# Indirect gathers of source rows, with and without an index bound, in a graph network on one core

### What does this kernel compute?

```python
def L0(x, src, dst, theta_w, theta_b, phi_w, phi_b):
    x_src = x[src]
    x_dst = x[dst]
    e = relu((x_dst - x_src) @ theta_w.T + theta_b + x_src @ phi_w.T + phi_b)
    out = segment_max(e, dst, num_segments=x.shape[0])
    return where(isfinite(out), out, 0.0)

def L1(x, edge_ft, norm, ..., src, dst):
    loop_msg = ccorr(x, loop_rel) @ w_loop
    msg = ccorr(x[src], edge_ft) @ w_in
    agg = segment_sum(msg, dst, num_segments=n_nodes) * norm
    h = agg + w_bias + loop_msg
    return tanh(batchnorm(h))

x = layernorm(x + L0(x, src, dst, ...))
x = layernorm(x + L1(x, edge_attr, deg ** -0.5, ..., src, dst))
```

### Which lines change?

The source gathers of two stages call a new helper, which passes neither `bounds_check` nor `oob_is_err=False`. The register that held the bound is no longer set in these two stages. The gathers by node (`max_rows`, `agg_rows`) stay on the old helper. Data, sizes, order and waits are as they were.

```diff
                     bounds_check=bound, oob_is_err=False).then_inc(done[w.slot(4)], 16)
+
+        def gather_sources(table, dest, w, done):
+
+            for j in range(J):
+                nc.gpsimd.indirect_dma_start(
+                    out=dest[:, w.slot(4), j, :], out_offset=None, in_=table,
+                    in_offset=bass.IndirectOffsetOnAxis(ap=src_cols[:, w.t * J + j:w.t * J + j + 1], axis=0)
+                    ).then_inc(done[w.slot(4)], 16)
...
-                b_x = nc.gpsimd.to_reg(N - 1)
-
                 def gather_src(w):
                     need(pool, a_xt, (w.t - 3) * C)
-                    gather(x, b_x, xs, src_cols, w, a_src)
+                    gather_sources(x, xs, w, a_src)
...
-                b_x1 = nc.gpsimd.to_reg(N - 1)
-
                 def gather_nodes(w):
                     need(pool, b_xt, w.t - 3)
-                    gather(x1, b_x1, xs, src_cols, w, b_xs)
+                    gather_sources(x1, xs, w, b_xs)
```

### What did one profiled run look like?

The page is one execution under the profiler, slowest core; times in us unless marked ns, Lnnn a source line. Parts: engine busy times, 40 slices in busy tenths (PEclk is TensorE's granted clock), DMA queues, the critical chain, the costliest instruction groups (busy, mean ns, idle before and its releaser), DMA issues. The chain is left out here.

```text
span 2196.6 us, 37043 instructions
## 1 busy us (share of the span) xinstructions
PE 1800.8 (82%) x9434; PEld 1379.4 (63%) x9434; DVE 1751.9 (80%) x4085; ACT 1287.3 (59%) x2255; POOL 1446.5 (66%) x1481
## 2 busy tenths in 40 slices
PE   4999988889988985999999979989989984555553
PEld 3777767777777773555555547777777773444443
DVE  5999986778787874888888866666666766888887
ACT  2566645788787874233333324444444446999998
POOL 4777746777777775877777737777777771333333
PEclk9999989999999997999999989999999995555555
DMA  3666665877777775566676637666666556999997
GB/s 89 199 209 202 210 224 174 255 234 245 231 229 219 235 222 190 184 200 206 199 210 197 205 143 236 221 217 207 204 205 202 192 192 252 400 403 400 400 401 307
DMA packets 196037, 513.43 MB, mean 234 GB/s; under 512 B 42430, under 2 KB 67036, under 8 KB 195994
## 3 DMA queue, kind: packets, MB, share of 16 engines
q1 hardware_dynamic: 84110, 232.18, 33.8%
q10 hardware_dynamic: 55436, 193.28, 22.4%
q0 software_dynamic: 56448, 87.51, 14.1%
HBM read 387.04 MB, written 192.50 MB: 264 GB/s over the span
## 5 line engine op out<-in xcount | busy, mean ns | idle before, releaser
L481 POOL DMA_INDIRECT ag<-agg_rows,ptr x392 | 392.9, 1002 | 148.0 <-issue 114.3
L481 POOL DMA_INDIRECT mg<-max_rows,ptr x392 | 391.1, 998 | 148.3 <-issue 113.4
L852 PE MATMUL p_ps_a<-w_dst,p_xt_sb 128*128 128x256 f32 x1568 | 365.6, 387 | 31.6 <-ACT p_xt_sb L873 31.5
L1232 PE MATMUL q_ps_h<-q_xt,w_h 128*128 128x512 f32 x1176 | 324.3, 411 | 55.7 <-DVE an L1313 55.6
L852 PEld LDWEIGHTS p_ps_a<-w_dst,p_xt_sb 128*128 128x128 f32 x1568 | 295.7, 194 | 75.3 <-ACT p_xt_sb L873 32.0
L515 PE MATMUL ps_y<-ident,th 128*128 128x128 f32 (+1 forms) x784 | 190.1, 423 | 166.8 <-ACT th L1395 135.0
L515 PEld LDWEIGHTS ps_y<-ident,th 128*128 128x128 f32 (+1 forms) x784 | 152.2, 221 | 204.6 <-DVE r_res L1442 184.5
L1232 PEld LDWEIGHTS q_ps_h<-q_xt,w_h 128*128 128x128 f32 x1176 | 208.9, 191 | 105.0 <-issue 67.9
L481 POOL DMA_INDIRECT xs<-in_x,src_cols x196 | 220.5, 1125 | 80.0 <-issue 80.0
L481 POOL DMA_INDIRECT b_xs_sb<-x,src_cols x196 | 196.5, 1003 | 67.0 <-issue 47.9
L1313 DVE TENSOR_SCALAR an<-ag,norm_node 128x256 f32<-128x256 f32 x392 | 120.0, 367 | 143.9 <-DMA ag<-agg_rows,ptr 143.9
(11 more groups left out here) (140 smaller groups left out, 3728.4 us busy)
## 6 DMA issues: line engine op xcount, KB each, us to landing
x_ring<-x SPq DMA_DIRECT2D x194, 512.0 KB, 5.8
p_x<-in_x SPq DMA_DIRECT2D x97, 512.0 KB, 4.6
x<-yo ACTq DMA_DIRECT2D x97, 512.0 KB
out<-r_yo ACTq DMA_DIRECT2D x97, 512.0 KB, 6.4
h_t<-hs ACTq DMA_DIRECT2D x73, 512.0 KB, 3.0
ht<-h_t SPq DMA_DIRECT2D x73, 512.0 KB, 7.2
max_rows<-rows ACTq DMA_DIRECT2D x49, 512.0 KB, 4.3
agg_rows<-b_rows_sb ACTq DMA_DIRECT2D x49, 512.0 KB, 5.3
```

Source lines behind the costliest of these rows:

```text
L481: nc.gpsimd.indirect_dma_start(out=dest[:, w.slot(4), j, :], out_offset=None, in_=table, in_offset=bass.IndirectOffsetOnAxis(ap=cols[:, w. ...
L852: mm = nc.tensor.matmul(ps_a[0:n, w.slot(2), j, :], xt[:, w.slot(2), c, j * P:j * P + n], w_dst[:, c, :], start=(c == 0), stop=(c == C - 1))
L1232: nc.tensor.matmul(part(ps_h[:, s, :, :], m, n), w_h[kw][:, c, m * P:(m + 1) * P], part(xt[kx][:, s, :, :], c, n), start=(k + c == 0), sto ...
```

### How fast was the old version?

| | us |
|---|---|
| median of 3 (range) | 2196.83 (2196.03 to 2198.96) |
| the profiled execution: time | 2198.75 |
| the profiled execution: span | 2196.6 |
| edge stage, first to last gather | 22.3 to 301.3 |
| convolution stage, first to last gather | 860.1 to 1256.1 |

### Did it help?

Run time stayed within half a per cent, up by 0.44%.

| | before | after |
|---|---|---|
| median, us | 2196.43 (2195.35 to 2198.96) | 2205.95 (2203.91 to 2211.49) |
| span of the profiled execution, us | 2196.6 | 2204.6 |
| gathers by node of the first layer, first issue, us | 335.0 | 342.8 |

The ratio after to before is 1.0044, with a 95% interval of 1.0031 to 1.0057: slower by 9.5 us.

What follows compares the result with a forecast made beforehand. The prediction took VectorE, nearly level with TensorE and GpSimd, to bound the edge stage and TensorE the convolution stage. A gain of 0 to 2 us in the edge stage and nothing in the convolution gave 2196 us, range 2188 to 2216 us.

Steps and rivals of the forecast that it cites:

- The check of the bound costs little: Source gathers of both stages: rows the bound skips save nothing, so gathers stay within some 50 ns of before.
- The convolution stage neither gains nor loses: Convolution stage: TensorE is always busy, so quicker gathers only lengthen the folds' wait; slower ones hide up to about 0.2 us.
- A quicker gather takes away TensorE's wait for gathered rows in the edge stage: Edge stage: TensorE's 27 waits for gathered rows, 9.6 us in 180 us, would go, yet VectorE has no idle time.
- A quicker gather could only gain where VectorE and GpSimd stretch each other: Edge stage: at most 0.1 us in a tile, 5 us over 49 tiles; likeliest gain 0 to 2 us.
- The other side: Edge stage: a path 0.1 us longer without a bound, 196 x 0.1 = 20 us, none in the convolution, 2216 us.

### Why was the prediction wrong?

**Main cause.** The kernel became slower by 9.5 us (ratio 1.0044) because in the edge stage the quicker gathers settle into another rhythm against VectorE, which has no idle time there. Each tile of VectorE takes 5.99 us in place of 5.70 in the steady rhythm (5.74 on the mean from 60 to 300 us before, where three tiles took 6.0 to 6.2). VectorE builds each tile's one-hot rows with four comparisons of 392 columns (`hot_q`) and four of 128 (`hot_p`). A `hot_q` that no gather disturbs takes 0.33 us to the start of the next instruction. Before, one of the four takes 0.37 us, because a gather ends inside it. After, two of them take 0.43 and 0.53 us, because a gather ends later inside each. That makes the block of eight 2.38 us in place of 2.13, and the two scans behind it take 0.04 us more.

With the bound left out in the edge stage alone the ratio was 1.0042, and in the convolution stage alone 0.9998. With the comparisons reading from PSUM, which halved their rate, VectorE's block no longer depends on the gathers: 3.15 us in each tile and 6.71 to 6.72 us for the tile with either form, at ratios of 1.0183 and 1.0188. So the unbounded gather does not stretch VectorE wherever it falls: the stretch needs comparisons at doubled rate between SBUF operands.

GpSimd needs the same time for a tile as VectorE in both kernels: four gathers of 1.13 us on the mean and 0.30 us ahead of each before, 1.19 and 0.30 us after, 5.74 and 5.99 us in all. Each engine holds the other up, and from 60 to 300 us neither waits for more than 0.2 us in all for anything else that the profile shows. No run separates which of the two is the first to fall behind. In the kernels with PSUM GpSimd waited for free buffers, so they leave this open.

**The sum.** The block of the third tile starts at 45.57 us before and 45.85 after, that of the last tile at 314.01 and 324.90. So by there the loss is 10.9 us, nearly all of it 44 steady tiles at 0.25 us, 11 us. Behind the last block 3.1 us come back: VectorE waits there for TensorE 0.40, 1.86 and 2.86 us before and 2.01 us in all after. The next stage starts 7.8 us later (335.0 to 342.8), and the profiled spans differ by 8.0 us. The rest of the 9.5 us is below what one profile of each kernel can place.

**How the rhythms differ.** A gather that starts inside a scan of VectorE is held, and ends a fixed time after VectorE's next instruction starts. With the bound that is 0.89 us (start 72.78, end 74.02, next scan at 73.13), and without it 0.83 us (start 86.75, end 88.69, next instruction at 87.86; and 58.68, 60.08, 59.25 with the comparisons in PSUM). Before, the gather starts 0.35 us ahead of the second scan and loses 0.24 us. After, it starts 0.07 us behind that scan's start, and has to sit out all of it: 1.94 us. It and its successor then end inside the block of comparisons. The kernel before has this too in some tiles, as its timeline shows (start us, duration us, engine, line, operation), first GpSimd:

```profile
95.75 1.94 POOL L481 DMA_INDIRECT xs<-in_x,src_cols  x1 [0.30 <-issue]
97.99 0.99 POOL L481 DMA_INDIRECT xs<-in_x,src_cols  x1 [0.30 <-issue]
```

and VectorE:

```profile
97.98 0.40 DVE L712 TENSOR_SCALAR hot_q<-iota_q,dst_q 128x392 bf16<-128x392 f32 x1
...
98.50 0.65 DVE L712 TENSOR_SCALAR hot_q<-iota_q,dst_q 128x392 bf16<-128x392 f32 x1
99.07 0.27 DVE L714 TENSOR_SCALAR hot_p<-iota_p,dst_p 128x128 bf16<-128x128 f32 x1
...
104.12 0.41 DVE L712 TENSOR_SCALAR hot_q<-iota_q,dst_q 128x392 bf16<-128x392 f32 x1
```

There a comparison takes 0.57 us to its successor, in place of 0.33, and the tile 104.12 - 97.98 = 6.14 us. The bounded gathers do the same harm in the wrong place; before, most tiles were in a good one. All but one of the `hot_q` from 60 to 300 us of the kernels before and after, sorted by where a gather ends inside them, show that the place decides, with either form of the gather:

| a gather ends, us behind the start of the hot_q | hot_q to its successor, us | gathers |
|---|---|---|
| none ends inside | 0.33 on the mean | bounded 124 times, unbounded 81 times |
| 0.21 to 0.23 | 0.37 to 0.38 | bounded, 33 times |
| 0.29 to 0.31 | 0.44 to 0.45 | bounded, 5 times |
| 0.31 to 0.33 | 0.43 | unbounded, 40 times |
| 0.41 to 0.43 | 0.53 | unbounded, 40 times |
| 0.48 to 0.49 | 0.57 | bounded, 4 times |

With the comparisons reading from PSUM it was 0.53 us wherever a gather ended, from 0.05 to 0.53 us behind the start. So where a gather ends sets VectorE's loss. That it is the 0.05 us in the spacing that moves the ends from one place to the other is argued, and no run shows it. Kernels with unbounded gathers and a memset of one or of 64 columns between them kept the spacing of 1.25 to 1.27 us, and with it the slow tile (5.99 and 6.02 us, ratios 1.0032 and 1.0043). A memset of 256 columns ahead of each gather overshot the spacing of bounded gathers (1.43 us and more in place of 1.30) and stretched the comparisons itself (ratio 1.0133). Unbounded gathers in the good place were never run.

What holds a gather that starts in a scan is read from the times above and was not tried alone. The Trainium skill, SBUF — State Buffer, section "Who interferes with whom", says that a VectorE instruction with two SBUF inputs contends with GpSimd instructions that read SBUF, and one in a two-port mode with any GpSimd instruction. By that rule both the scans (inputs `caps` and `bt` in SBUF) and the comparisons collide with gathers, and the trace agrees: up to 1.94 us for a gather that starts in a scan, and 0.10 and 0.20 us on two comparisons. The same section says that the second to start is shut out for the whole instruction; here the measurement shows less, comparisons that lost 0.04 to 0.24 us to gathers of 0.95 to 1.94 us, and in the kernel after one that starts together with a gather and loses nothing (both start at 88.99, and the next comparison at 89.32).

Point by point:

- *The check of the bound costs little; gathers within some 50 ns of before.* Right for the gather by itself: the median went from 1.00 to 0.95 us in both stages. Not for what it takes in the edge stage with its holds: there the mean rose from 1.13 to 1.19 us.
- *The convolution stage neither gains nor loses.* Right: with that stage's bound left out alone the ratio was 0.9998, and the folds behind the gathers waited 41.1 us for TensorE between 900 and 1240 us in place of 28.9.
- *A quicker gather takes away TensorE's wait for gathered rows in the edge stage.* Wrong: 9.6 us in 27 waits became 14.0 us in 30 from 120 to 300 us. One gather of each four is now held to 1.94 us; that this is what delays the rows was not tried alone.
- *A quicker gather could only gain where VectorE and GpSimd stretch each other, 0.1 us in a tile at most, and likeliest is a gain of 0 to 2 us.* This is the step that failed. The collisions stood in the sum as a gain (5 us over 49 tiles at most) or as nothing, and never as a loss, and no reason was given for that sign. The rows of the kernel before showed gathers of up to 1.94 us beside a minimum of 0.994, so collisions were in sight. Moving the gathers changed where they collide, and VectorE lost 0.25 us in each tile, 11 us over 44 tiles.
- *The other side: issuing without a bound takes a path 0.1 us longer.* The time went to that side, not on that way: the gather became 0.05 us shorter. The measured 2206 us lies inside 2188 to 2216 us only because of this term, which didn't come true; that is luck.

### What carries over to other kernels?

Where GpSimd and VectorE wait for nothing but each other, as in this edge stage, a change of 0.05 us in one instruction can move the rhythm in which they meet, and cost more than it saves. Look at one tile of both timelines and ask where each GpSimd instruction begins and ends against VectorE's scans and doubled-rate comparisons, not only how long it is. Look at the mean of a gather beside its median: the median fell by 0.05 us here while the mean rose by 0.06. A busy share of 100% can hide such losses: VectorE was busy for 60 of 60 us (180 to 240 us) in both kernels, and only its number of instructions (126 and 122) told of the slower tile.

### What did the runs show of the hardware?

- Issuing an indirect gather of 128 rows takes 0.942 us at least without a bound and 0.994 with one.
- A gather that starts in a scan with two SBUF operands was stretched from 0.95 to as much as 1.94 us, and ended 0.83 us after VectorE's next instruction started (0.89 us with a bound).
- A doubled-rate comparison of 392 columns in which a gather ends takes longer the later it ends there: 0.37 us at 0.22 us, 0.43 at 0.32, 0.53 at 0.42, and 0.33 with none. Reading from PSUM it takes 0.53 us in every place.
- The comparisons kept their rate with 393 and 129 columns: 2.13 us for the block, as with 392 and 128. The Trainium skill, VectorE: DVE Perf Modes, section "Mode 2×_2P — use both read ports for one tensor", asks for an outermost dimension that is even, or odd and equal in source and destination; the trace agrees. Reading from PSUM did take the doubled rate away: 3.15 us for the block.
- A short GpSimd memset between two gathers is free in GpSimd's time: 0.11 us of it left the spacing at 1.25 us. One of 0.27 us made it 1.27, and one of 0.33 us, with a wait for a semaphore ahead of it, 1.43 to 1.48.
